# A node table normalized and stored in four pieces, with its squares taken on ScalarE

## The diff under test

The table is cut into pieces of 25, 25, 24 and 24 blocks. VectorE centers a piece, ScalarE squares it, VectorE sums the squares, ScalarE takes the root, VectorE scales the piece, and SyncE stores it; the pieces follow one another with these steps interleaved. The step that moves offsets and keys goes from the end of a pass to its beginning, so the first values are set one step lower.

```diff
+PIECES = (slice(0, 25), slice(25, 50), slice(50, 74), slice(74, BLOCKS))
...
             stream(0, count)
-            sp.wait_ge(nodes_ready, 1)
-            sp.dma_start(x1.rearrange("(b p) f -> p b f", p=P), table[:, 0:BLOCKS, :]).then_inc(x1_stored, 16)
+            for a, piece in enumerate(PIECES):
+                sp.wait_ge(nodes_ready, a + 1)
+                sp.dma_start(x1.rearrange("(b p) f -> p b f", p=P)[:, piece, :], table[:, piece, :]
+                             ).then_inc(x1_stored, 16)
             stream(1, count)
-            sp.wait_ge(nodes_ready, 2)
             whole = N_NODES // P
-            sp.dma_start(out[0:whole * P, :].rearrange("(b p) f -> p b f", p=P), table[:, 0:whole, :]
-                         ).then_inc(out_stored, 16)
+            for a, piece in enumerate(PIECES):
+                sp.wait_ge(nodes_ready, len(PIECES) + a + 1)
+                full = slice(piece.start, min(piece.stop, whole))
+                sp.dma_start(out[0:whole * P, :].rearrange("(b p) f -> p b f", p=P)[:, full, :], table[:, full, :]
+                             ).then_inc(out_stored, 16)
             sp.dma_start(out[whole * P:, :], table[0:N_NODES - whole * P, whole, :]).then_inc(out_stored, 16)
-            sp.wait_ge(out_stored, 32)
+            sp.wait_ge(out_stored, (len(PIECES) + 1) * 16)
...
-            pool.wait_ge(x1_stored, 16)
+            pool.wait_ge(x1_stored, len(PIECES) * 16)
...
-                    act.wait_ge(windows_moved, (0 if n == 0 else count + 1) + j + 1)
+                    act.wait_ge(windows_moved, (0 if n == 0 else count) + j + 1)
...
+            def squared_nodes(piece):
+                return work[:, 0:BLOCKS * FEAT].rearrange("p (b f) -> p b f", f=FEAT)[:, piece, :]
+
+            def square_nodes(n, a):
+
+                act.wait_ge(centered, n * len(PIECES) + a + 1)
+                nc.scalar.activation(squared_nodes(PIECES[a]), table[:, PIECES[a], :], ACT.Square).then_inc(squared, 1)
+
+            def root_variances(n, a):
+
+                act.wait_ge(var_ready, n * len(PIECES) + a + 1)
+                nc.scalar.activation(node_b[:, PIECES[a]], node_a[:, PIECES[a]], ACT.Sqrt, scale=1.0 / FEAT,
+                                     bias=eps[:, 0:1]).then_inc(std_ready, 1)
+
             def deviations(n):
-                act.wait_ge(var_ready, n + 1)
-                nc.scalar.activation(node_b[:], node_a[:], ACT.Sqrt, scale=1.0 / FEAT, bias=eps[:, 0:1]
-                                     ).then_inc(std_ready, 1)
+                square_nodes(n, 0)
+                for a in range(1, len(PIECES)):
+                    square_nodes(n, a)
+                    root_variances(n, a - 1)
+                root_variances(n, len(PIECES) - 1)
...
                     r0 = round_of(dve, j, 0)
                     st = Steps(dve, s.dve_prologue, j * PROLOGUE_STEPS[n])
+                    dve.wait_ge(s.onehot_ready[1], r0)
+                    st.done(nc.vector.tensor_scalar(offs[:], offs[:], FEAT, None, ALU.add))
+                    st.need(st.done(nc.vector.tensor_scalar(plan[:, :, 0:TILES], plan[:, :, 0:TILES], float(P), None,
+                                                            ALU.add)))
+                    dve.nop().then_inc(windows_moved, 1)
                     dve.wait_ge(s.counts_reset, j + 1)
                     st.need(st.done(nc.vector.memset(split[1][:], 0.0)))
...
-                    st.need(st.n)
-
-                    dve.wait_ge(s.onehot_ready[1], r + 1)
-                    st.done(nc.vector.tensor_scalar(offs[:], offs[:], FEAT, None, ALU.add))
-                    st.done(nc.vector.tensor_scalar(plan[:, :, 0:TILES], plan[:, :, 0:TILES], float(P), None, ALU.add))
                     assert st.n == TAIL_STEPS[n], ("tail", n, st.n)
                     st.need(st.n)
-                    dve.nop().then_inc(windows_moved, 1)
+                    dve.sem_inc(dve_turns, 1)
 
             def first_windows():
 
-                st.done(nc.vector.tensor_copy(offs[:], offs0[:]))
-                chain(nc.vector.tensor_copy(plan[:], plan0[:]))
-                dve.nop().then_inc(windows_moved, 1)
+                st.done(nc.vector.tensor_scalar(offs[:], offs0[:], -FEAT, None, ALU.add))
+                st.done(nc.vector.tensor_copy(plan[:, :, TILES:PLAN], plan0[:, :, TILES:PLAN]))
+                chain(nc.vector.tensor_scalar(plan[:, :, 0:TILES], plan0[:, :, 0:TILES], -float(P), None, ALU.add))
+
+            def center_nodes(a):
+
+                nodes, mean = table[:, PIECES[a], :], node_c[:, PIECES[a]]
+                chain(nc.vector.tensor_reduce(node_a[:, PIECES[a]], nodes, AX_X, ALU.add))
+                chain(nc.vector.tensor_scalar(mean, node_a[:, PIECES[a]], 1.0 / FEAT, None, ALU.mult))
+                nc.vector.tensor_tensor(nodes, nodes, mean.unsqueeze(2).broadcast_to(list(nodes.shape)), ALU.subtract
+                                        ).then_inc(centered, 1)
+
+            def add_squares(n, a):
+
+                dve.wait_ge(squared, n * len(PIECES) + a + 1)
+                sq_ = work[:, 0:BLOCKS * FEAT].rearrange("p (b f) -> p b f", f=FEAT)[:, PIECES[a], :]
+                nc.vector.tensor_reduce(node_a[:, PIECES[a]], sq_, AX_X, ALU.add).then_inc(var_ready, 1)
+
+            def scale_nodes(n, a):
+
+                nodes, inverse = table[:, PIECES[a], :], node_c[:, PIECES[a]]
+                dve.wait_ge(std_ready, n * len(PIECES) + a + 1)
+                chain(nc.vector.reciprocal(inverse, node_b[:, PIECES[a]]))
+                nc.vector.tensor_tensor(nodes, nodes, inverse.unsqueeze(2).broadcast_to(list(nodes.shape)), ALU.mult
+                                        ).then_inc(nodes_ready, 1)
 
             def normalize(n):
 
-                nodes = table[:, 0:BLOCKS, :]
-                sq_ = work[:, 0:BLOCKS * FEAT].rearrange("p (b f) -> p b f", f=FEAT)
-                chain(nc.vector.tensor_reduce(node_a[:], nodes, AX_X, ALU.add))
-                chain(nc.vector.tensor_scalar(node_c[:], node_a[:], 1.0 / FEAT, None, ALU.mult))
-                chain(nc.vector.tensor_tensor(nodes, nodes, node_c[:].unsqueeze(2).broadcast_to([P, BLOCKS, FEAT]),
-                                              ALU.subtract))
-                chain(nc.vector.tensor_tensor(sq_, nodes, nodes, ALU.mult))
-                nc.vector.tensor_reduce(node_a[:], sq_, AX_X, ALU.add).then_inc(var_ready, 1)
-                dve.wait_ge(std_ready, n + 1)
-                chain(nc.vector.reciprocal(node_c[:], node_b[:]))
-                nc.vector.tensor_tensor(nodes, nodes, node_c[:].unsqueeze(2).broadcast_to([P, BLOCKS, FEAT]),
-                                        ALU.mult).then_inc(nodes_ready, 1)
+                last = len(PIECES) - 1
+                center_nodes(0)
+                for a in range(1, last + 1):
+                    center_nodes(a)
+                    add_squares(n, a - 1)
+                    if a > 1:
+                        scale_nodes(n, a - 2)
+                add_squares(n, last)
+                scale_nodes(n, last - 1)
+                scale_nodes(n, last)
...
             first_windows()
-            dve.wait_ge(x1_stored, 16)
+            dve.wait_ge(x1_stored, len(PIECES) * 16)
```

More of the change, by code:

```diff
@@ L78, in need @@
         self.eng.wait_ge(self.sem, self.base + n)
-BODY_STEPS, PROLOGUE_STEPS, TAIL_STEPS = (8, 9), (5, 6), (10, 12)
+BODY_STEPS, PROLOGUE_STEPS, TAIL_STEPS = (8, 9), (7, 8), (8, 10)
 def build(nc, x, x_nodes, x_self, src, dst, dst_rows, sh, feat, rel, dist, identity, w1_0, b1_0, w2_0, si, w1_1, b1_1,
@@ L192, in build @@
         w2_scaled = sem("w2_scaled")
+        centered = sem("centered")
+        squared = sem("squared")
         var_ready = sem("var_ready")
```

## The computation

```python
x = _layernorm(x + L0_gnn(x, edge_index, edge_attr_4, edge_attr_32, W1, b1, W2, b2, si_w0, si_w1))
x = _layernorm(x + L1_gnn(x, edge_weight, edge_attr_3, edge_index, w1, b1, w2, b2))
# each gnn: Fj = x[src]; an MLP of the edge's attribute gives the weights; messages = products and
# sums over 8 channels; out = segment_sum(messages, dst)
# _layernorm(x) = (x - mean(x)) / sqrt(var(x) + 1e-5), over the 32 features
```

## Where the time went without the edit

| what | value |
|---|---|
| median of 3 runs | 4191.23 us (4188.38 to 4191.39) |
| the profiled execution's own time | 4180.82 us |
| its span in the trace | 4179.0 us |
| busy share PE, PEld, DVE, ACT, POOL | 86%, 52%, 79%, 53%, 72% |
| chain that ended last | POOL 58%, issue 25%, PE 7%, DVE 6%, DMA 3% |
| indirect gathers of layers 0 and 1 | 1568 of 964 ns, 1568 of 960 ns |
| ACT on 128x1024 (one-hots, L502) | 1043 ns each |
| end of layer 0 in the trace, end of the span | about 2068 to 2099 us, 4147 to 4179 us |

### One profiled run, no edit

One profiled execution on the slowest core, in us unless ns is written; L12 is line 12 of the kernel. 1 busy time (PEld: TensorE's weight loads), 2 busy tenths in 40 slices (PEclk: granted clock), 3 DMA queues, 4 the chain that ended last, 5 costly groups with the idle time before them and its releaser, 6 DMA issues.

```text
span 4179.0 us, 79599 instructions
## 1 busy us (share of the span) xinstructions
PE 3584.4 (86%) x24746; PEld 2173.1 (52%) x24746; DVE 3311.0 (79%) x5246; ACT 2201.5 (53%) x6573; POOL 3017.6 (72%) x3143
## 2 busy tenths in 40 slices
PE   5888888888888888888649999999999999999995
PEld 3555555555555555555425555555555555555553
DVE  7777777777777777777749988888888889888887
ACT  3555555555555555555325555555555556555553
POOL 5777777777777777777367777777777777777772
PEclk8999999999999999999879999999999999999998
DMA  3111111111111111111132212121212212121212
GB/s 103 33 29 33 29 33 29 34 33 29 33 29 33 29 33 29 33 31 31 18 48 47 46 39 47 37 47 37 47 37 47 47 37 48 37 47 37 47 37 32
DMA packets 220966, 159.83 MB, mean 38 GB/s; under 512 B 125489, under 2 KB 194994, under 8 KB 220466
## 3 DMA queue, kind: packets, MB, share of 16 engines
q0 software_dynamic: 100352, 51.58, 8.8%
q1 hardware_dynamic: 84946, 90.16, 8.2%
q10 hardware_dynamic: 35650, 17.88, 1.6%
HBM read 148.94 MB, written 10.43 MB: 38 GB/s over the span
## 4 chain that ended last, share of the span: by engine, by line
POOL 58%; issue 25%; PE 7%; DVE 6%; DMA 3%; DVEq 1%; POOLq 0%; ACT 0%; SPq 0%; ACTq 0%
POOL rows L364 58%; PE red L687 4%; PE wps L674 2%; DMA rows<-x_rows,src 2%; DVE prod L984 1%; DVE q L1036 1%; DMA src<-in_src 1%; PE wps L667 1%; DVE t_a L1022 0%; DVEq L1064 0%; DVE table L1060 0%; POOLq L381 0%; DMA x_rows<-table 0%; PE acc L701 0%; DMA rows<-in_x,src 0%
## 5 line engine op out<-in xcount | busy, mean ns | idle before, releaser
L364 POOL DMA_INDIRECT rows<-x_rows,src x1568 | 1504.6, 960 | 567.2 <-issue 562.7
L364 POOL DMA_INDIRECT rows<-in_x,src x1568 | 1512.1, 964 | 507.9 <-issue 498.5
L687 PE MATMUL red<-prod,ident 128*128 128x336 f32 (+2 forms) x6272 | 1753.6, 436 | 0.0
L687 PEld LDWEIGHTS red<-prod,ident 128*128 128x128 f32 x6272 | 1145.9, 193 | 651.1 <-issue 189.5
L493 ACT ACTIVATE gap<-iota,slot_plan 128x128 bf16<-128x128 f32 x3136 | 943.7, 387 | 85.3 <-DVE t_b L1087 76.0
L984 DVE TENSOR_TENSOR prod<-wps,q 128x896 f32<-128x896 f32 x784 | 836.3, 1084 | 191.2 <-PE wps L674 175.9
L667 PE MATMUL wps<-bias_parts,ones 64*128 64x448 bf16 (+1 forms) x2352 | 463.6, 391 | 517.4 <-DVE prod L978 324.4
L674 PE MATMUL wps<-w_sb,hidden 64*128 64x256 f32 (+1 forms) x4704 | 903.8, 487 | 0.0
L511 ACT ACTIVATE sums<-red 128x336 f32<-128x336 f32 (+2 forms) x392 | 168.6, 430 | 1084.1 <-PE red L687 1083.1
L667 PEld LDWEIGHTS wps<-bias_parts,ones 64*128 64x128 bf16 x2352 | 114.5, 94 | 1039.6 <-DVE prod L978 422.1
L674 PEld LDWEIGHTS wps<-w_sb,hidden 64*128 64x128 f32 x4704 | 487.5, 204 | 70.4 <-issue 25.6
(11 more groups left out here) (125 smaller groups left out, 3117.4 us busy)
## 6 DMA issues: line engine op xcount, KB each, us to landing
mlp<-in_dist SPq DMA_DIRECT2D x196, 256.0 KB
mlp<-in_feat SPq DMA_DIRECT2D x98, 256.0 KB
rows<-in_x,src POOLq DMA_INDIRECT x1568
rows<-x_rows,src POOLq DMA_INDIRECT x1568
frames<-frame ACTq DMA_DIRECT2D x49, 144.0 KB
geo<-frames ACTq DMA_DIRECT2D x98, 72.0 KB
src<-in_src SPq DMA_DIRECT2D x196, 8.0 KB, 1.6
geo<-in_sh ACTq DMA_DIRECT2D x98, 32.0 KB, 1.7
```

The source lines that it names most:

```text
L364: nc.gpsimd.indirect_dma_start(out=rows[z][:, t, :], out_offset=None, in_=table_rows, in_offset=bass.IndirectOffsetOnAxis(ap=src_sb[z][:, ...
L687: ins = nc.tensor.matmul(red[:, bank * 512:bank * 512 + cols], ident[:], pr[:, i, :, a:b, :], start=(i == 0), stop=(i == MUL - 1))
```

## Measured

Run time stayed within half a per cent, down by 0.3%.

The changed kernel takes 4178.86 us (median of 7 runs, 4176.0 to 4183.5), the kernel before 4191.23 us in 7 runs beside it: ratio 0.997, 95% interval 0.9959 to 0.9981, so 8 to 17 us faster. The two traces are therefore compared stretch by stretch, not by their spans.

A forecast was written before the change was run, and what follows sets the result against it. Normalization and store, overlapping nothing at each layer's end, were taken as the path; 9.5 us back per end, 19 in all, taken as 20, gave 4171 us, between 4163 and 4181, with 0.92 for faster by over 0.2%.

The forecast's parts named there:

- The squares on ScalarE: End of each layer: squaring, 3.4 us, leaves VectorE; a piece of 800 columns should cost ScalarE about 0.9 us beside VectorE's work.
- the moved step: End of each layer: moving offsets and keys leaves the path there, 1.6 us with its waits.
- Which stretch counts: End of each layer: normalization, then store, overlap nothing; 31.5 us in a row at the end, the same work between layers.
- VectorE's row: After the last additions: VectorE done near 17 us instead of 20.3, pieces ready after about 9.5, 14, 16 and 17.
- the small operations: In VectorE's normalization: some 15 more small operations with their hand-overs, costing about 2 us.
- The stores from the second piece on: End of each layer: last three stores queue, 2.4 us transfer each, 1.5 us to start and land; end near 22 us.
- From the ends to the total: Whole kernel: 9.5 us back at each end of a layer, 19 us in all, taken as 20.
- The moved step is hidden: Beginning of a pass: step costs 1.3 us, hidden by VectorE's 21.91 us idle in layer 1, GpSimd's gathers in layer 0.
- The way to the other side: Normalization: ScalarE switches function tables seven times a layer, four stores wait in turn, nothing won: 4193 us; no separate chance given.

## Afterwards

### Why the prediction was right in direction and range, and too large in size

**The main cause.** The kernel became faster because the stores of the first pieces run while VectorE is still normalizing the later ones. Before, the whole store stood behind the whole normalization, 11.2 us at the end and 10.7 us between the layers. With the normalization still in four pieces but one store, the changed kernel became 12.5 us slower (4185.15 against 4172.67 us on one chip) and could no longer be told from the kernel before (ratio 0.9995, 0.9985 to 1.0004); the traces put the two stretches at 29.3 us each instead of 24.3 and 23.35, 11.0 us. The squares on ScalarE come second, 7.7 us by the traces and 7.8 by the times when VectorE takes them back, and the moved step third, 2.0 us by the traces. Cutting the table costs part of this again: with four pieces and the squares on VectorE the normalization takes 20.96 us instead of 18.70, 4.5 us in the two layers. The sum, 11.0 + 7.7 + 2.0 - 4.5, is the 16.2 us that the two stretches gave back.

The two stretches around the ends of the layers, from the traces, in us:

| kernel | last additions of layer 0 to first gather of layer 1 | last additions of layer 1 to end | sum less than before |
|---|---|---|---|
| before | 32.3 | 31.5 | |
| changed, first trace | 24.25 | 23.4 | 16.2 |
| changed, second trace | 24.3 | 23.35 | 16.1 |
| offsets and keys moved at a pass's end again | 25.6 | 24.15 | 14.1 |
| squares on VectorE again | 28.5 | 26.9 | 8.4 |
| pieces, but one store | 29.3 | 29.3 | 5.2 |
| one piece, squares on ScalarE, one store | 30.5 | 29.7 | 3.6 |

**Which stretch counts: right.** The prediction said that normalization and store lie bare on the path at both ends. Every microsecond taken there in a trace came back in the times within their scatter: 11.0 us by the traces and 12.5 by the times for the single store, 7.7 and 7.8 for the squares, 2.0 and 3.2 for the move.

**VectorE's row: right.** VectorE's work on the table was to be done 17 us after the last additions instead of 20.3, with pieces ready after 9.5, 14, 16 and 17 us. The trace has 17.2, and 9.8, 14.0, 16.0 and 17.2. Of its terms only the moved step was off, 1.3 us instead of 1.6, because a hand-over of 0.31 us stays between the last additions and the first reduction; the small operations cost about 2 us as estimated. The squares are worth 3.6 to 4.1 us at each end, but only with the pieces: with the table in one piece VectorE waited 2.88 us for ScalarE's square of 3,136 columns and won 0.6 us.

**The stores from the second piece on: mis-sized.** The prediction let the last three stores queue up behind the second piece, ready 14 us after the last additions, with 2.4 us of transfer each and 1.5 us to start and land, and put the end near 22 us. These terms add up to 22.7, so 0.7 us were already lost in the adding. The trace has 23.4. The queue was as described: from 4173 us on three stores follow one another with hardly a gap. But starting and landing take 1.05 and 1.3 us, 0.85 more than the 1.5 supposed, the three transfers take 6.45 us, 0.75 less than the 7.2 supposed, and a trickle of 0.6 us that was in no term follows them. The split of the store could be read before the change: of its 11.2 us at the end, 8.8 are transfer and 2.4 start and landing, and not 9.5 and 1.5. Each end gave back 8.1 us instead of 9.5. The Trainium skill says in "DMA: Bandwidth & Descriptors", section "Anatomy of one DMA — SWDGE (gpsimd) path", that the fixed cost of a transfer is mostly the wait for the confirmation that its last byte has landed. The stores here go out by another queue, and the traces agree only in part: 1.3 us pass behind the last packet, but 1.05 us before the first one too.

**The trickle.** In three traces the last 0.5 to 1.0 us of packets move at about 11 GB/s: in both of the changed kernel, and in that with pieces and one store. In just these three an 8 KB packet of the instruction queue ran for 0.5 to 0.7 us while the table was being stored for the last time; in the other four it did not, and there is no trickle. The cause is not shown, since no run moved that packet, but it makes up the 0.5 us by which the way from the last piece to the end (6.1 us) exceeds that of the variants with the squares on VectorE (5.65) and with the step back at a pass's end (5.6).

**From the ends to the total: rounded up, and then short.** The prediction took 20 us where twice 9.5 is 19. The ends gave 16.2, the times 12.4 in the first measurement (4178.86 against 4191.23 us) and 14.7 in the second (4172.67 against 4187.4). Every kernel with the change or parts of it comes out 1.4 to 3.8 us below what their ends give back: 14.7 for 16.1, 11.5 for 14.1, 6.9 for 8.4, 2.3 for 5.2, 1.5 for 3.6, and 12.4 for 16.2. Where the moved step is in, about 0.75 us of this is seen in the traces (next point). The rest is no larger than the scatter of single runs, but all six differences lie on one side, so a small loss in the loops may be real; this stays open.

**The moved step is hidden: right for VectorE, not quite for GpSimd.** The prediction said that the 1.3 us of this step cost nothing at the beginning of a pass. In layer 1 VectorE's wait for rows shrank from 21.91 to 20.58 us, as forecast. In layer 0 the addition to the keys (0.95 us on 128x1568) runs while GpSimd gathers, and the gather under it took 1.58 us instead of 0.94; with the step back at the end of the pass that gather took 0.94. In layer 1 the addition still runs when the first gather starts, and that gather took 1.05 us instead of 0.94. GpSimd's gathers are the chain there, so about 0.75 of the 2 us won by the move were paid back. The Trainium skill names such a lock in "SBUF — State Buffer", section "Who interferes with whom": copies and tensor-scalar operations of VectorE in their two-port modes keep GpSimd out of a shared pair of ports. The trace agrees with it.

**The way to the other side did not come.** The prediction's rival let ScalarE reload its function table between squares and roots, seven times a layer; in the order of the kernel squares and roots alternate only five times. The trace shows a root 0.03 us behind a square, and VectorE never idle in the row. The whole trace of the changed kernel has two table loads, at 0.74 and 29.51 us, 1.28 us each. The Trainium skill, "ScalarE: Activation LUTs", section "What ACT_TABLE_LOAD costs", gives about 2.66 us for a switch to another set; no such time is in the row, so here both ran without a switch.

**A rival from the two traces, tested.** In the first trace of the changed kernel both loops were over 9 us longer than before, as if the change slowed the gathers. A second trace of the same program had loops 12.1 us shorter in all. In every trace the span less the two stretches of the table above is the busy time of the gathers plus 1098 to 1101 us (before: 4115.2 and 3016.7; changed: 4134.1 and 3033.7, then 4122.0 and 3022.3). So the pace of the 3,136 gathers, which scatters from run to run, sets the rest of the span.

### What to carry to other kernels

Where a barrier between two phases is a row of whole-array steps and then a store, cut the array and let the stores follow the pieces: the gain is the part of the store that fits under the remaining compute, and the last pieces' backlog plus one start and one landing stays. So split a store's time into start, transfer and landing before forecasting what pieces hide. Giving a step to an idle engine paid here only where its old engine had another piece to work on meanwhile: 7.7 us with four pieces, 1.2 us in the two layers with one. Compare two traces by the stretches that the change touches, and take the scatter of the pacing loop out first, since it can be larger than the gain.

### What the runs showed of the hardware

- The gathers' pace differs from run to run of one program: 1568 gathers of layer 0 took 1521.0 and 1513.6 us in two traces, those of layer 1 1512.7 and 1508.7. What makes it differ was not found.
- Stores of 128-byte rows moved at 218 GB/s for about 1.8 us and then at about 174 GB/s, in the one whole store of the kernel before as in stores that followed one another; a single piece of 400 KB stayed near 217. About 1.05 us passed from a piece's end to its store's first packets, and 1.3 us from the last packets to the end of the span, in all seven traces.
- At the end of three traces one 8 KB packet of the instruction queue lay within the table's last store, and the last packets trickled at about 11 GB/s for 0.5 to 1.0 us; in the four others there was neither. That the one causes the other was not tested.
- VectorE's addition to the keys (128x1568, 0.95 us) stretched the gather that ran beside it from 0.94 to 1.58 us.
- ScalarE squares 3,136 columns in 2.82 us where VectorE takes 3.43.
